# Row statistics of two context chunks moved from the own attention to the handover behind it

## The diff under test

The statistics of the two head chunks leave the table of the own attention. VectorE now takes three tiles of the first while it waits for the own output projection. The fourth, the first chunk's aggregation and the four tiles of the second follow where it waits for the cross queries, and the second chunk's aggregation follows the base of the cross attention. GpSimd takes both chunks' roots and normalises them after VectorE has split the cross queries, not before the own attention's end. Its root for the tokens now comes first.

```diff
-    for k, c in enumerate(chunks["last"][:HEAD]):
-        g = HEAD_AT + HEAD_STEP * k
-        for t in range(len(c.tiles)):
-            BESIDE["own"][g + t // 2].append(("row_statistics", c, t))
-        BESIDE["own"][g + TILES // 2].append(("statistics", c, 0))
@@ GpSimd
-            for c in chunks["last"][:HEAD]:
-                root(c.index % 2, len(c.tiles))
-                normalise(c)
-
             pool.wait_ge(sem("own_scored"), OWN.batches)
             root(TOKEN_SLOT, 1)
             for r in ring:
                 fill(r[:, CTX:], 0.0, "pads_zeroed")
+            pool.wait_ge(sem("cross_q_split"), 1)
+            for c in chunks["last"][:HEAD]:
+                root(c.index % 2, len(c.tiles))
+                normalise(c)
             pool.wait_ge(sem("valued"), chunks["cross"][-1].index + 1)
@@ VectorE, attend(), after the heads
+                if at is OWN:
+
+                    for t in range(len(head[0].tiles) - 1):
+                        chunk_row_statistics(head[0], t)
                 dve.wait_ge(sem(f"{at.name}_product"), 1)
@@ VectorE
+            head = chunks["last"][:HEAD]
             attend(OWN, "gate_msa")
             token_queries(CROSS)
+            chunk_row_statistics(head[0], len(head[0].tiles) - 1)
+            chunk_statistics(head[0])
+            for t in range(len(head[1].tiles)):
+                chunk_row_statistics(head[1], t)
             split_queries(CROSS)
             make_base(OUT["cross"][1], None)
+            chunk_statistics(head[1])
             attend(CROSS, None)
```

More of the change, by code:

```diff
@@ L62 @@
 HEAD = 2
-HEAD_AT, HEAD_STEP = 9, 3
 PADDED = 2
```

## The computation

```python
h = layer_norm(x) * (1 + scale_msa) + shift_msa
x = x + mha(*split(h @ qkv_w + qkv_b)) @ self_o_w * gate_msa + ...   # own
q = layer_norm(x, g, b) @ q_w + q_b
k, v = split(context @ kv_w + kv_b)                                  # cross
x = x + mha(q, k, v) @ cross_o_w + cross_o_b
x = x + mlp(layer_norm(x) * (1 + scale_mlp) + shift_mlp) * gate_mlp
# second block
xq  = (1 + scale_q)  * normalise(x)       + bias_q
xkv = (1 + scale_kv) * normalise(context) + bias_kv      # row mean and variance
k, v = split(xkv @ Wkv + bkv)                            # last
out = x + mha(xq @ Wq + bq, k, v) @ Wp + bp
```

## The kernel as it stood

| what | before |
|---|---|
| median of 3 runs | 443.51 us |
| profiled execution | 444.15 us, slowest core's span 442.0 us |
| busy share PE, DVE, ACT, POOL | 91%, 77%, 70%, 28% |
| the chain that ended last | PE 53%, DVE 27%, ACT 7% |
| own attention's last batches, and the handover | to 86 us, and 86 to 96 us |
| granted TensorE clock, slices of 11 us from 66.3 us | 9, 6, 9 tenths |
| aggregation of one chunk (four `bn_aggr`) on VectorE | 0.37 us |
| the epsilon added to a chunk's variances | 0.17 us where nothing else runs |
| root, subtraction, product on GpSimd for one chunk | 1.05, 1.04, 1.04 us |
| TensorE turns the rows of the two head chunks at | 99.45 and 106.86 us |

### One profiled run, no edit

The page is one execution under the profiler, slowest core; times in us unless marked ns, Lnnn a source line. Parts: engine busy times, 40 slices in busy tenths (PEclk is TensorE's granted clock), DMA queues, the critical chain, the costliest instruction groups (busy, mean ns, idle before and its releaser), DMA issues.

```text
span 442.0 us, 11472 instructions; the slowest of 8 cores (438.4 to 442.0 us)
## 1 busy us (share of the span) xinstructions
PE 402.6 (91%) x4633; PEld 196.9 (45%) x4633; DVE 338.2 (77%) x808; ACT 310.2 (70%) x418; POOL 123.6 (28%) x171
## 2 busy tenths in 40 slices
PE   5999986889898999989999989788999999999987
PEld 4674333455333444444444434643344444444432
DVE  4566888459898989989798801388999999999801
ACT  1673566453658888787888798533588889788894
POOL 4126465812223544455544430100000000000000
PEclk9799999699999999999999999999999999999999
DMA  6869999844106275848011116995053763500000
GB/s 185 287 146 187 206 274 242 204 118 128 37 25 121 57 147 98 158 93 140 27 51 37 38 37 112 131 146 79 0 83 55 92 95 63 72 1 3 1 1 8
DMA packets 16893, 44.05 MB, mean 100 GB/s; under 512 B 3860, under 2 KB 10136, under 8 KB 15048
## 3 DMA queue, kind: packets, MB, share of 16 engines
q1 hardware_dynamic: 15432, 38.39, 43.5%
q0 software_dynamic: 1408, 4.92, 4.1%
HBM read 32.61 MB, written 10.69 MB: 98 GB/s over the span
## 4 chain that ended last, share of the span: by engine, by line
PE 53%; DVE 27%; ACT 7%; issue 3%; POOL 0%; DVEq 0%; ACTq 0%; POOLq 0%
DVE max_part L943 22%; PE ps L1308 19%; PE ps L1264 12%; PE ps L1281 9%; ACT probs L724 5%; PE ps L1125 4%; PE ps L1110 1%; PE ps L1315 1%; PE ps L1151 1%; DVE stats L847 1%; PE ps L1169 1%; PE ps L1163 1%; PE ps L1227 1%; ACT kp L674 0%; PE ps L1135 0%
## 5 line engine op out<-in xcount | busy, mean ns | idle before, releaser
L943 DVE TENSOR_REDUCE max_part<-ps 128x1 f32<-128x512 f32 (+2 forms) x422 | 271.5, 694 | 26.3 <-PE ps L1264 24.5
L724 ACT ACTIVATE probs<-ps 128x1024 f32<-128x1024 f32 (+1 forms) x224 | 223.3, 1009 | 55.4 <-PE ps L1281 50.9
L1308 PE MATMUL ps<-probs,cross_values 128*17 128x256 f32 x816 | 65.1, 385 | 3.6 <-ACT probs L724 3.0
L1308 PE MATMUL ps<-probs,last_values 128*17 128x256 f32 x816 | 65.1, 385 | 2.4 <-ACT probs L724 1.7
L1281 PE MATMUL ps<-cross_queries,keys 51*128 51x128 bf16 x816 | 59.2, 218 | 1.1 <-issue 0.6
L1264 PE MATMUL ps<-keys,cross_queries 51*128 51x512 bf16 (+1 forms) x156 | 50.8, 374 | 3.4 <-DVE max_part L943 1.3
L1281 PE MATMUL ps<-last_queries,keys 51*128 51x128 bf16 x816 | 53.2, 218 | 0.1
L1264 PE MATMUL ps<-keys,last_queries 51*128 51x512 bf16 (+1 forms) x156 | 51.1, 376 | 0.0
L553 POOL TENSOR_TENSOR rstd<-mv,minus_half 128x4 f32<-128x4 f32 (+2 forms) x19 | 17.3, 910 | 96.2 <-DVE mv L860 96.2
L1281 PEld LDWEIGHTS ps<-cross_queries,keys 51*128 51x128 bf16 x816 | 37.9, 94 | 10.7 <-issue 7.7
L1281 PEld LDWEIGHTS ps<-last_queries,keys 51*128 51x128 bf16 x816 | 35.9, 94 | 12.8 <-issue 9.8
(11 more groups left out here) (149 smaller groups left out, 448.0 us busy)
## 6 DMA issues: line engine op xcount, KB each, us to landing
keys<-last_k_parts SPq DMA_DIRECT2D x48, 200.1 KB, 8.6
keys<-cross_k_parts SPq DMA_DIRECT2D x24, 200.1 KB, 6.8
cross_k_parts<-kp POOLq DMA_DIRECT2D x12, 384.0 KB, 10.6
last_k_parts<-kp SPq DMA_DIRECT2D x12, 384.0 KB, 3.3
nat<-in_ctx SPq DMA_DIRECT2D x12, 256.0 KB, 3.5
keys<-cross_k_parts SPq DMA_DIRECT2D x24, 128.0 KB, 8.8
keys<-cross_k_parts SPq DMA_DIRECT2D x24, 72.1 KB, 2.5
keys<-own_k_parts SPq DMA_DIRECT2D x48, 32.0 KB, 6.0
```

Source lines behind the costliest of these rows:

```text
L724: nc.scalar.activation(probs[:, g % 2, :, 0:n, :].rearrange("p s t q -> p s (t q)"), src, ACT.Exp, scale=SCALE).then_inc(sem(f"{at.name}_e ...
L943: nc.vector.tensor_reduce(max_part[:, p % 2, half, k:k + 1], src.rearrange("p b n -> p (b n)"), AX_X, ALU.max).then_inc(sem(f"{at.name}_ma ...
L1308: last = nc.tensor.matmul(ps[32 * n:32 * n + VW, O_BANK, 0:2 * P], values[at.name][:, t, p, :], probs[:, g % 2, :, n, :], start=(t < TILES ...
```

## On the chip

The edit hardly moved the run time (-0.36%).

The kernel became 0.36% faster: ratio 0.9964, 95% interval 0.9947 to 0.9982, about 1.6 us. The median is 443.48 us (441.27 to 460.23, 20 runs) beside 444.73 us for the kernel before in the same comparison. The profiled execution took 443.40 us, with cores from 436.5 to 441.2 us (before 438.4 to 442.0 us). The ratio leaves out executions in which one die ran longer at a lower clock, as in that of 460.23 us.

A forecast was written before the change was run, and what follows sets the result against it. The prediction took the kernel as bound by dependences that hop between engines. Its terms, 0.49 + 0.79 - 0.1 = 1.2 us off 443.51, gave 442.3 us; it predicted 442.2 us, range 440.7 to 443.6.

The forecast's parts named there:

- The clock: Own attention: an earlier VectorE shortens TensorE's idle before the granted clock falls and may avoid it, up to 2 us more, outside the sum.
- The rows in the chain: Own attention: of the removed statistics only one pair of row statistics stands in the chain of waits, 0.49 us off.
- GpSimd's hold: Handover to the cross attention: GpSimd's subtraction holds VectorE's product for the heads, 1.08 us instead of 0.29, so 0.79 us off.
- The cost of the moved work: Handover: moved statistics fit into waits, though GpSimd's root may hold the epsilon by about 1 us; 0.1 us charged.
- The rival, a fall of the clock in the ramp of the cross attention: Clock fall moves into the dense ramp at 98 to 105 us: 2.5 us lost, 444.8 us; chance of slower 0.10.

## Afterwards

### Why the prediction was right, and what its sum left out

The forecast was 1.2 us faster than 443.51 us, 442.2 to 442.3 us, from two gains: 0.49 us of row statistics out of the own attention's chain, and 0.79 us from GpSimd no longer holding VectorE's product for the heads; less 0.1 us for the moved work. The change gained 0.36% (ratio 0.9964, 0.9947 to 0.9982), 1.6 us. The direction is as forecast and both places are real, but the sum is not composed as forecast: **the largest single part, about 1 us as a mean of the cores, is TensorE's clock**, which the sum left out and the text gave as a possible extra. That the size came near is in part luck: the two places gave 0.95 us at equal clock where 1.2 us was forecast, and the clock came on top. The time itself, 443.48 us, lies in the range of 440.7 to 443.6 us only just, as the base of 443.51 us was the median of three runs and the kernel before took 444.73 us over twenty.

- *The clock.* In the kernel before TensorE idled 1.06 us in the own attention, waiting for VectorE to cut the last pair's maxima into parts. In three traced executions with this wait, every core that had been at full clock from 60 to 72 us (16 of 16) then had it lowered to half, so that eight value sums took 1.05 us instead of 0.63. With the rows out of VectorE's way the wait is 0.63 us and 5 of 17 such cores lost the clock. That the wait matters is shown by the kernel before with two useless matmuls laid into it and nothing moved: 0 of 6 such cores lost the clock, and the mean span of the cores fell from 441.17 to 439.96 us, 1.21 us, while the stretch itself is only 0.1 us shorter at equal clock. The wait is not the whole condition: of 8 cores whose clock had fallen and come back just before, 7 met the same 1.06 us and kept it. The size of the clock's part depends on how it is reckoned: 1.15 us of the 1.57 us with the rows moved alone, 0.98 us of the 1.93 us with the whole change (each less what the stretches lost at equal clock), and 0.68 us if cores of equal mean clock are compared. How much of the 1.6 us of the slowest core it makes is not measured.
- *The rows in the chain, 0.49 us forecast.* At full clock the stretch between the second and third finish of the own attention went from 10.20 to 9.78 us, 0.42 us. Moving the rows alone, to a wait late in the same attention, took 1.57 us off the mean span (441.37 to 439.80 us), which is this 0.42 us and the clock.
- *GpSimd's hold, 0.79 us forecast.* This term was mis-sized: it was read from one core. There the heads took 1.08 us instead of 0.29, but on the eight cores they took 0.29 to 1.08 us; where they escaped, the sum `x<-y,base` was held instead on two cores (0.82 and 0.87 us instead of 0.29). From the heads to the first wide maximum the kernel before took 8.60 to 9.32 us, mean 9.04, and the changed one 8.51 to 8.52 us: 0.53 us, which is what the term measured. Moving GpSimd's work alone took 0.55 us off that stretch and 0.62 us (441.37 to 440.75 us) off the mean span.
- *The cost of the moved work, 0.1 us forecast.* None was found. The statistics in the handover leave 0.78, 0.33 and 0.72 us of their three waits idle, and GpSimd's later root did not hold VectorE's small operation beside it, which took 0.17 us.
- *The rival, a fall of the clock in the ramp of the cross attention.* It did not occur: from 90 us on the granted clock is 1.00 on every traced core of both kernels.

The mean span of the cores fell by 1.93 us with the whole change on one chip (441.17 to 439.24 us). The kernel's time is that of its slowest core. In both traced executions of the changed kernel that was a core with an earlier fall of the clock, between 60 and 72 us, which the change doesn't touch: 8 of 24 traced cores had one with the statistics where they were, and 7 of 24 with them moved. This is the likely reason why the executions still scatter from 441.3 to 445.3 us; what starts those earlier falls stays open.

The Trainium skill, page "SBUF — State Buffer", section "SBUF: two separate sides", says that VectorE operations in a two-port mode or with two inputs in SBUF and GpSimd's operations take one port pair in turns, each for its whole instruction. The traces agree for GpSimd's 512-wide operations: with the rows moved alone the heads, begun at 84.56 us beside a GpSimd product of 84.19 to 85.23 us, ended at 85.37 us, while the sum with an input in PSUM took its 0.29 us beside another. For the root they differ: in the changed kernel the epsilon was added in 0.17 us, at 95.18 us, inside GpSimd's root of 94.61 to 95.63 us, though the same addition took 0.88 us beside a subtraction in the kernel before, and the measurement decides.

### What to carry to other kernels

Price work that stands ahead of a wait of TensorE twice: by its own time, and by what the granted clock does behind the longer wait. Here moving the rows alone gave 0.42 us on the chain and about 1.1 us of clock, and two useless matmuls in the wait brought the clock part alone. Count the cores that lose the clock anywhere, not only behind the wait in question: here seven of eight cores that had lost it earlier had none to win back there. And read a hold between GpSimd and VectorE on all cores, as a stretch from a fixed start to a fixed end: on one core it shows on one instruction at its worst, on the next on another instruction or not at all.

### What the runs showed of the hardware

- The granted clock fell from 2.4 to 1.2 GHz behind a wait of TensorE of 1.06 us (on core 1 it was busy for 3.42 us from 71 to 76 us) on 16 of 16 cores that had been at 2.4 GHz from 60 to 72 us; with that wait at 0.63 us it fell on 5 of 17, with it at 0.43 us or filled on 0 of 9. On cores whose clock had fallen and come back between 60 and 72 us the wait of 1.06 us was followed by a fall on only 1 of 8. I had not expected a fall so regular from a wait so short. A fall made the stretch from the second to the last finish 13.2 to 15.9 us instead of 12.6.
- GpSimd's root of 128 by 4 elements, 1.02 us long, did not hold VectorE's addition of the epsilon beside it (0.17 us), while its subtraction of 128 by 512, as long, did (0.88 us, on core 1 of the kernel before).
- Row statistics (`bn_stats`) were not held by GpSimd: two took 0.49 us beside its subtraction in the own attention, against 0.47 us where GpSimd did nothing (core 1 of the kernel before).
